# Gated linear attention kept query by query, in the order of its recurrence

## The chip, the cores and the metric

One core of one Trainium2 chip runs the whole program as a single launch. The metric is the device time of that launch in microseconds; smaller is better. TensorE does the matrix products (PE in the profile, PEld for its weight loads), VectorE is DVE, ScalarE is ACT, GpSimd is POOL, and SyncE (SP) issues the transfers. On-chip memory is SBUF; matmul results land in PSUM (`ps`, eight banks of 512 columns of f32).

## The reference, cut to what matters

The program is one layer of a perceiver: cross attention of 32 x 64 queries on 1601 context rows, then gated linear attention with a feed-forward part, then a slot router. The change touches the gated linear attention alone. For an input `x` of shape (32, 64, 128) the first axis is its time (32 steps) and the second is its batch (64 queries), since the reference swaps them:

```python
xb = jnp.swapaxes(rmsnorm(x, scale1), 0, 1)          # 64 queries, 32 steps, 128 channels
q, k, v = xb @ wq.T, xb @ wk.T, xb @ wv.T            # 16 heads of 8
alpha = sigmoid((silu(xb @ wg1.T + bg1) @ wg2.T + bg2) / 16)
S = alpha_t[..., None] * S + k_t[..., :, None] * v_t[..., None, :]     # 32 steps
o_t = einsum('bhk,bhkv->bhv', q_t, S)
o = layernorm_per_head(o)
out = (o * silu(xb @ wog.T + bog)) @ wo.T
x = x + swapaxes(out, 0, 1)
```

What is computed does not change, only the order in which the 2048 columns (tokens) lie in memory.

## The kernel before

Activations lie with the 128 channels on the partitions and the 2048 tokens as columns; `slot(k)` is the k-th stretch of 2048 f32 columns of one large buffer, `chunk(buf, c)` its c-th quarter of 512 columns, and `NC` is 4. Each engine runs a list of instructions written out by hand; the order between engines is set by semaphores (`wait_ge`, `then_inc`), and nothing plans it at build time.

The columns come in token order: column 64 t + q holds step t of query q, so that a query's steps lie 64 columns apart. The recurrence of one value channel v is one instruction of DVE, a scan over all 2048 columns (L1182) of decay (`slot(7)`) and the products of keys and values (`slot(9 + v % 2)`). It needs the 32 steps of a query side by side (column 32 q + t, called query order below), and a decay of 0 at each query's first step (L1167).

Before, the projections (`gemm`, L640) read `slot(3)` in token order, and their results stay in token order. The turn into query order is made by whoever writes the scan's inputs: ACT's sigmoid (L1026) writes the decay with a step of 32 columns, and the key-value products (L1174) are written with a step of 32 columns too. The turn back is made by whoever reads the scan's result: `query_state` (L630), which multiplies by the queries and reads the scanned state with a step of 32 columns. For each v, three quarters of it run on POOL (L793) and one on DVE (L1187). All records of `query_state` carry line L630, those of `gemm` L640.

On PE the order is: norm2 and the first RMS norm (`spread_back`, L233), then six projections of four matmuls each (values, queries, keys, two for the gates, and the output gate), which share the two halves of PSUM. One f32 matmul of 512 columns is two records in the trace. Then for each v the spread of the values over a head's rows (`pe_values_out`, L654) and the sum over heads (`pe_head_sum`, L665). The projection of values starts on quarter c as soon as DVE has written quarter c of `slot(3)` (L304). After the eight steps v follow a layer norm per head (`normo`), the product with the output gate (L1191), and the output projection (`gemm` with `g_wo`), which starts on quarter c once that quarter is gated; DVE adds its result to the input (L1195), and the second RMS norm follows (L320 to L331). POOL adds the result to X meanwhile (L796) and then fills a buffer with zeros (L799).

The loop over v on DVE is, for each v: four key-value products, the scan (L1182), the last quarter of `query_state`. On POOL it is: wait for scan v, then quarters 0, 1 and 2 of `query_state`.

Of the kernel before, what the change touches and what calls it, by code (L numbers as in the profile page):

```python
# [16 lines left out]
ALU = mybir.AluOpType  # L17
# [3 lines left out]
P = 128  # L21
# [70 lines left out]
def perceiver(nc, x_t, ctx_t, w_a, w_b, out_t):  # L92
    with ExitStack() as stack:
# [20 lines left out]
        def w(name):  # L114
            a, col, rows, cols = WHERE[name]
            return (WA, WB)[a][0:rows, col:col + cols]
# [6 lines left out]
        def slot(k, n=1):  # L123
            return arena[:, k * TOK:(k + n) * TOK]

        def chunk(buf, c):
            return buf[:, c * CH:(c + 1) * CH]
# [495 lines left out]

        def by_query(buf):

            return buf.rearrange("p (b t) -> p t b", t=B)

        def query_state(engine, v, c):

            return engine.tensor_tensor(chunk(QS[v % 2], c).rearrange("p (t b) -> p t b", b=NQ),  # L630
                                        chunk(slot(4), c).rearrange("p (t b) -> p t b", b=NQ),
                                        by_query(slot(11 + v % 2))[:, 8 * c:8 * c + 8, :], ALU.mult)

        def gemm(pe, weight, src, banks, done, ready=None, free=None, c0=0, rows=P):
            for c in range(NC):
                if ready is not None:
                    pe.wait_ge(*(ready(c) if callable(ready) else (s[ready], c + 1)))
                if free is not None:
                    pe.wait_ge(s[free], c + 1)
                PE.matmul(ps[0:rows, banks + c, :], weight, chunk(src, c), start=True, stop=True)\  # L640
                    .then_inc(s[done], 1)

# [164 lines left out]
        def _(pe):  # L807
# [46 lines left out]

            gemm(pe, w("g_wv"), slot(3), 4, "v_ps", ready=lambda c: (s["rms_ready"], c + 1))
            gemm(pe, w("g_wq"), slot(3), 0, "gq_ps")
            gemm(pe, w("g_wk"), slot(3), 4, "gk_ps", ready=lambda c: (s["gla_step"], 3 + 3 * c))
            gemm(pe, w("g_wg1"), slot(3), 0, "g1_ps", free="gq")
            gemm(pe, w("g_wog"), slot(3), 4, "og_ps", free="gk")
            gemm(pe, w("g_wg2"), slot(2), 0, "g2_ps", ready="g1", free="g1")  # L860
# [9 lines left out]
            norm_pe(pe, "normo", lambda c: pe.wait_ge(s["o"], c + 1))  # L870
            gemm(pe, w("g_wo"), slot(9), 4, "wo_ps", ready="gated")
            rms2_pe(pe)
# [116 lines left out]
        def _(act):  # L989
# [34 lines left out]
            for c in range(NC):  # L1024
                act.wait_ge(s["g2_ps"], c + 1)
                A.activation(by_query(slot(7))[:, 8 * c:8 * c + 8, :],  # L1026
                             ps[:, c, :].rearrange("p (t b) -> p t b", b=NQ), ACT.Sigmoid,
                             bias=bg2_scaled, scale=1.0 / 16.0).then_inc(s["decay"], 1)
# [57 lines left out]
        def _(dve):  # L1086
# [79 lines left out]

            V.memset(slot(7).rearrange("p (b t) -> p b t", t=B)[:, :, 0:1], 0.0).then_inc(s["gla_step"], 1)  # L1167
            dve.wait_ge(s["gla_step"], 3 + 3 * NC)
            for v in range(D):
                for c in range(NC):  # L1170
                    dve.wait_ge(s["vv_ps"], NC * v + c + 1)
                    if v >= 2:
                        dve.wait_ge(s["scan"], v - 1)
                    V.tensor_tensor(by_query(slot(9 + v % 2))[:, 8 * c:8 * c + 8, :],  # L1174
                                    ps[:, c, :].rearrange("p (t b) -> p t b", b=NQ),
                                    chunk(slot(5), c).rearrange("p (t b) -> p t b", b=NQ), ALU.mult)\
                        .then_inc(s["kv"], 1)
# [235 lines left out]
```

## Time and profile before

| what | value |
|---|---|
| median of three runs | 971.94 us (971.88 to 975.69) |
| the profiled execution | 971.03 us, its span 969.2 us |
| PE busy | 857.2 us (88%) |
| ACT busy | 514.4 us (53%) |
| DVE busy | 487.6 us (50%) |
| POOL busy | 91.9 us (9%) |

The span is the time from the first to the last instruction of the profiled execution; the time of an execution is 1.8 us longer. A matmul's end in the trace is modelled, and PE's busy share is not its share of peak. The gated linear attention takes the stretch from about 669 to 795 us of the span, that is about an eighth of it; the first 650 us are the cross attention, which the change leaves alone.

### The profile page before, as it was taken

To read this page: it belongs to the slowest core of one execution; us is meant where nothing else is said; L and a number is where in the kernel's file an instruction comes from. 1 tells how busy PE (TensorE), PEld (TensorE's weight loads), DVE (VectorE), ACT (ScalarE), POOL (GpSimd) and SP (SyncE) were. 2 spreads that over 40 slices of the span, in tenths; PEclk is the share of its full clock that TensorE was granted. 3 is DMA by queue.
4 is the path that set the end of the run, shared out by engine and by line. 5 is a ranking of instruction groups with operands and counts; after the bars stand their busy time and mean duration, and the time that the engine had idled before them with its cause. 6 is when DMAs were issued, how large, how long until landed. Compare 5 with 4: busy or idle time off the path is not lost.

```text
span 969.2 us, 29763 instructions
## 1 busy us (share of the span) xinstructions
PE 857.2 (88%) x12430; PEld 594.4 (61%) x12430; DVE 487.6 (50%) x788; ACT 514.4 (53%) x571; POOL 91.9 (9%) x70
## 2 busy tenths in 40 slices
PE   6559999999999999999999999969675679976977
PEld 4345776777777777777777777746221245456366
DVE  4504445345345345345445445228499754354564
ACT  1136776777777777777777777833400041241622
POOL 2000000000000000000000000000055520000000
PEclk9669999999999999999999999989888799997989
DMA  7698677886887786786786786400200000000001
GB/s 201 111 270 199 160 171 155 179 178 153 176 178 156 173 182 155 173 182 156 172 182 156 171 185 154 103 3 1 65 0 1 1 1 0 1 1 0 1 1 44
DMA packets 88692, 110.29 MB, mean 114 GB/s; under 512 B 10192, under 2 KB 83920, under 8 KB 88272
## 3 DMA queue, kind: packets, MB, share of 16 engines
q1 hardware_dynamic: 88528, 108.73, 49.6%
q10 hardware_dynamic: 128, 1.05, 0.9%
q8 instruction: 27, 0.44, 0.2%
q14 instruction: 9, 0.07, 0.0%
HBM read 79.83 MB, written 28.33 MB: 112 GB/s over the span
## 4 chain that ended last, share of the span: by engine, by line
PE 72%; DVE 14%; DMA 6%; issue 3%; SPq 3%; ACT 1%; DVEq 0%; ACTq 0%
PE PS L428 20%; PE PS L460 11%; PE PS L341 11%; PE PS L348 10%; DVE arena L1182 4%; PE PS L233 3%; DMA k_turn<-arena 3%; DVE arena L1174 3%; PE PS L403 3%; PE PS L640 2%; DMA arena<-ctx_t 2%; SPq L379 2%; PE PS L241 2%; PE PS L220 2%; PE PS L880 1%
## 5 line engine op out<-in xcount | busy, mean ns | idle before, releaser
L497 ACT ACTIVATE arena<-PS 128x1024 f32<-128x1024 f32 (+1 forms) x416 | 402.5, 1021 | 174.4 <-PE PS L460 173.8
L428 PE MATMUL PS<-arena 128*32 128x128 f32 x6656 | 226.4, 276 | 0.0
L428 PEld LDWEIGHTS PS<-arena 128*32 128x32 f32 x6656 | 170.3, 109 | 63.1 <-ACT arena L497 44.6
L395 DVE COPY arena<-PS 128x512 f32<-128x512 f32 (+1 forms) x128 | 74.1, 589 | 210.0 <-PE PS L348 210.0
L460 PE MATMUL PS<-arena 64*128 64x128 f16 (+1 forms) x3328 | 135.6, 219 | 21.1 <-issue 18.5
L460 PEld LDWEIGHTS PS<-arena 64*128 64x128 f16 (+1 forms) x3328 | 97.9, 97 | 64.0 <-issue 49.5
L357 DVE TENSOR_SCALAR arena<-PS,WA 128x512 f16<-128x512 f32 (+1 forms) x128 | 81.0, 633 | 100.7 <-PE PS L341 100.7
L341 PE MATMUL PS<-arena,WA 96*128 96x512 f32 (+1 forms) x256 | 119.2, 571 | 10.8 <-DMA arena<-ctx_t 10.2
L348 PE MATMUL PS<-WA,arena 96*128 96x128 f32 (+1 forms) x832 | 123.4, 291 | 1.6 <-DVE QT L1107 1.6
L348 PEld LDWEIGHTS PS<-WA,arena 96*128 96x128 f32 (+1 forms) x832 | 100.6, 190 | 14.0 <-DVE QT L1107 2.5
L409 POOL TENSOR_TENSOR arena<-arena,WA 128x512 f16<-128x512 f32 x32 | 33.3, 1043 | 571.8 <-PE PS L428 519.7
L359 DVE SCALAR_TENSOR_TENSOR arena<-PS,WA,arena 128x512 f16<-128x512 f32 (+1 forms) x128 | 81.4, 636 | 4.5
L341 PEld LDWEIGHTS PS<-arena,WA 96*128 96x128 f32 x256 | 42.7, 197 | 42.8 <-issue 25.8
L1031 ACT COPY arena<-PS 128x512 f32<-128x512 f32 x4 | 2.2, 587 | 83.0 <-PE PS L665 83.0
L640 PE MATMUL PS<-arena,WB 128*128 128x512 f32 x96 | 42.9, 596 | 2.0 <-DVE arena L1191 1.4
L1182 DVE TENSOR_TENSOR_SCAN arena<-arena 128x2048 f32<-128x2048 f32 x8 | 39.3, 4912 | 0.3
L233 PE MATMUL PS<-stat,back 128*128 128x128 f32 x224 | 28.2, 288 | 10.9 <-DVE stat L273 5.5
L665 PE MATMUL PS<-arena,WB 128*128 128x512 f32 x32 | 23.3, 865 | 15.7 <-DVE arena L630 15.4
L233 PEld LDWEIGHTS PS<-stat,back 128*128 128x128 f32 x224 | 27.1, 202 | 12.3 <-DVE stat L273 6.4
L665 PE MATMUL PS<-AT,WB 128*128 128x512 f32 x32 | 22.2, 823 | 14.0 <-DVE AT L630 13.0
L403 PE MATMUL PS<-arena,WB 128*128 128x128 f32 x256 | 33.7, 274 | 0.5 <-DVE arena L533 0.5
L640 PEld LDWEIGHTS PS<-arena,WB 128*128 128x128 f32 x96 | 17.7, 190 | 23.7 <-issue 18.1
(182 smaller groups left out, 696.6 us busy)
## 6 DMA issues: line engine op xcount, KB each, us to landing
arena<-k_turn SPq DMA_DIRECT2D x256, 128.0 KB, 3.5
arena<-ctx_t SPq DMA_DIRECT2D x32, 600.4 KB, 5.5
arena<-k_turn SPq DMA_DIRECT2D x128, 144.2 KB, 4.0
k_turn<-arena SPq DMA_DIRECT2D x128, 128.0 KB, 3.0
k_turn<-arena SPq DMA_DIRECT2D x64, 144.2 KB, 2.9
WB<-w_b SPq DMA_DIRECT2D x1, 4106.5 KB, 27.4
arena<-arena SPq DMA_DIRECT2D x12, 128.0 KB, 2.4
X<-x_t SPq DMA_DIRECT2D x1, 1024.0 KB, 7.2
```

The costliest lines, as they stand in the source:

```text
L233: mm = PE.matmul(ps[:, bank, k * n:(k + 1) * n], matrix[:, at:at + P], stats[:, 0:n], start=True, stop=True)
L341: return PE.matmul(ps[:, bank, 0:n], w("x_wk"), ctx_sb[u][:, k0:k0 + n], start=True, stop=True)
L348: mm = PE.matmul(ps[0:n, bank, o:o + P], ctx_sb[u][:, k0:k0 + n], w("x_wv"), start=True, stop=True)
L357: V.tensor_scalar(hi, ps[:, bank, 0:n], bias("x_bk"), None, ALU.add).then_inc(s["k_high"], 1)
L359: V.scalar_tensor_tensor(lo, ps[:, bank, 0:n], bias("x_bk"), hi, ALU.add, ALU.subtract)\
L395: return V.tensor_copy(v_sb[u][0:rows, 4 * g:4 * g + n, :, 0:16], ps[0:rows, bank, 0:n * P].rearrange("p (n h m) -> p n h m", n=n, h=PAIRS))
L403: mm = PE.matmul(ps[:, bank, at:at + width], w(("sel_num", "sel_den")[k])[:, i * P:(i + 1) * P], o[:, i * width:(i + 1) * width], start=(i ...
L428: mm = PE.matmul(ps[32 * c:32 * c + 32, 4 + u, r * P:(r + 1) * P], v_sb[u][0:rows, i, h, :], p_sb[buf][0:rows, h * P:(h + 1) * P], start=( ...
L460: mm = PE.matmul(ps[0:rows, 2 * par + half, g * P:(g + 1) * P], k_stack[u][part, g, k0:k0 + rows], q_bd[u][part, g, :, :].rearrange("p e q ...
L497: A.activation(p_sb[P_RING[NB * u + i]][0:rows, :].rearrange("p (a n) -> p a n", a=2), ps[0:rows, 2 * par:2 * par + 2, :], ACT.Exp).then_i ...
L640: PE.matmul(ps[0:rows, banks + c, :], weight, chunk(src, c), start=True, stop=True)\
L1182: V.tensor_tensor_scan(slot(11 + v % 2), slot(7), slot(9 + v % 2), 0.0, ALU.mult, ALU.add)\
```

## The change

The projections of values, queries, keys, of the first gate layer and of the output gate now read `slot(3)` with a step of 64 columns (`queries`): 16 queries a matmul, 32 steps each. All that follows lies in query order, up to the output projection, which reads the gated result with a step of 32 columns (`batches`) and so puts its output back in token order. The sigmoid, the key-value products and `query_state` work on plain quarters. As a quarter of the queries needs all quarters of the tokens, the two projections at the ends wait for all four quarters before their first matmul.

```diff
-        def by_query(buf):
-
-            return buf.rearrange("p (b t) -> p t b", t=B)
+        def queries(buf, c):
+
+            n = NQ // NC
+            return buf.rearrange("p (b t) -> p t b", t=NQ)[:, n * c:n * c + n, :]
+
+        def batches(buf, c):
+
+            n = B // NC
+            return buf.rearrange("p (t b) -> p b t", b=B)[:, n * c:n * c + n, :]
...
-            return engine.tensor_tensor(chunk(QS[v % 2], c).rearrange("p (t b) -> p t b", b=NQ),
-                                        chunk(slot(4), c).rearrange("p (t b) -> p t b", b=NQ),
-                                        by_query(slot(11 + v % 2))[:, 8 * c:8 * c + 8, :], ALU.mult)
-
-        def gemm(pe, weight, src, banks, done, ready=None, free=None, c0=0, rows=P):
-            for c in range(NC):
-                if ready is not None:
+            return engine.tensor_tensor(chunk(QS[v % 2], c), chunk(slot(4), c), chunk(slot(11 + v % 2), c), ALU.mult)
+
+        def gemm(pe, weight, src, banks, done, ready=None, free=None, part=chunk):
+
+            if ready is not None and part is not chunk:
+                pe.wait_ge(s[ready], NC)
+            for c in range(NC):
+                if ready is not None and part is chunk:
                     pe.wait_ge(*(ready(c) if callable(ready) else (s[ready], c + 1)))
                 if free is not None:
                     pe.wait_ge(s[free], c + 1)
-                PE.matmul(ps[0:rows, banks + c, :], weight, chunk(src, c), start=True, stop=True)\
-                    .then_inc(s[done], 1)
+                rows, out = part(src, c), ps[:, banks + c, :]
+                if part is not chunk:
+                    out = out.rearrange("p (a b) -> p a b", b=rows.shape[2])
+                PE.matmul(out, weight, rows, start=True, stop=True).then_inc(s[done], 1)
...
-            gemm(pe, w("g_wv"), slot(3), 4, "v_ps", ready=lambda c: (s["rms_ready"], c + 1))
-            gemm(pe, w("g_wq"), slot(3), 0, "gq_ps")
-            gemm(pe, w("g_wk"), slot(3), 4, "gk_ps", ready=lambda c: (s["gla_step"], 3 + 3 * c))
-            gemm(pe, w("g_wg1"), slot(3), 0, "g1_ps", free="gq")
-            gemm(pe, w("g_wog"), slot(3), 4, "og_ps", free="gk")
+            gemm(pe, w("g_wv"), slot(3), 4, "v_ps", ready="rms_ready", part=queries)
+            gemm(pe, w("g_wq"), slot(3), 0, "gq_ps", part=queries)
+            for c in range(NC):
+                pe.wait_ge(s["gla_step"], 3 + 3 * c)
+                PE.matmul(ps[:, 4 + c, :].rearrange("p (t b) -> p t b", b=B), w("g_wk"), queries(slot(3), c),
+                          start=True, stop=True).then_inc(s["gk_ps"], 1)
+            gemm(pe, w("g_wg1"), slot(3), 0, "g1_ps", free="gq", part=queries)
+            gemm(pe, w("g_wog"), slot(3), 4, "og_ps", free="gk", part=queries)
             gemm(pe, w("g_wg2"), slot(2), 0, "g2_ps", ready="g1", free="g1")
...
-            gemm(pe, w("g_wo"), slot(9), 4, "wo_ps", ready="gated")
+            gemm(pe, w("g_wo"), slot(9), 4, "wo_ps", ready="gated", part=batches)
...
-                A.activation(by_query(slot(7))[:, 8 * c:8 * c + 8, :],
-                             ps[:, c, :].rearrange("p (t b) -> p t b", b=NQ), ACT.Sigmoid,
+                A.activation(chunk(slot(7), c), ps[:, c, :], ACT.Sigmoid,
                              bias=bg2_scaled, scale=1.0 / 16.0).then_inc(s["decay"], 1)
...
-            V.memset(slot(7).rearrange("p (b t) -> p b t", t=B)[:, :, 0:1], 0.0).then_inc(s["gla_step"], 1)
+            V.memset(slot(7).rearrange("p (t b) -> p t b", b=B)[:, :, 0:1], 0.0).then_inc(s["gla_step"], 1)
...
-                    V.tensor_tensor(by_query(slot(9 + v % 2))[:, 8 * c:8 * c + 8, :],
-                                    ps[:, c, :].rearrange("p (t b) -> p t b", b=NQ),
-                                    chunk(slot(5), c).rearrange("p (t b) -> p t b", b=NQ), ALU.mult)\
+                    V.tensor_tensor(chunk(slot(9 + v % 2), c), ps[:, c, :], chunk(slot(5), c), ALU.mult)\
                         .then_inc(s["kv"], 1)
```

The memset touches the same columns as before; only its names differ.

## Rows read from the trace of the kernel before

**Rows 1.** The page's chain that ended last, shares of the span by line.
```profile
PE PS L428 20%; PE PS L460 11%; PE PS L341 11%; PE PS L348 10%; DVE arena L1182 4%; PE PS L233 3%; DMA k_turn<-arena 3%; DVE arena L1174 3%; PE PS L403 3%; PE PS L640 2%; DMA arena<-ctx_t 2%; SPq L379 2%; PE PS L241 2%; PE PS L220 2%; PE PS L880 1%
```
**Rows 2.** Timeline, 655 to 712 us: start, us, engine, line, operation, count, idle before.
```profile
666.22 3.43 DVE L304 SCALAR_TENSOR_TENSOR arena<-arena,WB,PS 128x512 f32<-128x512 f32 x4
668.69 20.77 PE L640 MATMUL PS<-arena,WB 128*128 128x512 f32 x48
...
677.64 7.57 SPq L763 DMA_DIRECT2D arena<-arena  x12
...
688.26 3.80 ACT L1026 ACTIVATE arena<-PS,small 128x512 f32<-128x512 f32 x4
...
692.17 0.11 DVE L1167 MEMSET arena<- 128x64 f32 x1 [12.17 <-ACT arena L1026]
692.32 3.62 DVE L1174 TENSOR_TENSOR arena<-PS,arena 128x512 f32<-128x512 f32 x4
...
695.97 4.43 DVE L1182 TENSOR_TENSOR_SCAN arena<-arena 128x2048 f32<-128x2048 f32 x1
```
**Rows 3.** Timeline of one step v of the loop, 710 to 720 us.
```profile
710.17 1.03 DVE L630 TENSOR_TENSOR AT<-arena 128x512 f32<-128x512 f32 x1
710.22 5.38 POOL L630 TENSOR_TENSOR AT<-arena 128x512 f32<-128x512 f32 x3 [4.36 <-DVE arena L1182]
711.12 3.75 DVE L1174 TENSOR_TENSOR arena<-PS,arena 128x512 f32<-128x512 f32 x4
711.25 1.13 PE L665 MATMUL PS<-AT,WB 128*128 128x512 f32 x2 [2.44 <-DVE AT L630]
...
714.90 4.98 DVE L1182 TENSOR_TENSOR_SCAN arena<-arena 128x2048 f32<-128x2048 f32 x1
715.13 1.03 PE L654 MATMUL PS<-arena,spread 96*128 96x512 bf16 x4
```
**Rows 4.** One line's instructions, ns min/median/max, first and last start.
```profile
L1182 DVE TENSOR_TENSOR_SCAN arena<-arena x8: 4426/4978/5010, 696.0 to 763.5; 128x2048 f32<-128x2048 f32 x8
L630 POOL TENSOR_TENSOR arena<-arena x12: 1506/1522/2426, 700.5 to 762.7; 128x512 f32<-128x512 f32 x12
L796 POOL TENSOR_TENSOR X<-X,arena x4: 1252/1258/1273, 793.6 to 797.3; 128x512 f32<-128x512 f32 x4
```
**Rows 5.** Groups by line and form, DVE, 740 to 870 us: busy us, mean ns.
```profile
L1174 DVE TENSOR_TENSOR arena<-PS,arena 128x512 f32<-128x512 f32 x12 | 11.2, 1051 | 0.0
...
L278 DVE TENSOR_TENSOR arena<-arena,PS 128x512 f32<-128x512 f32 x8 | 5.5, 688 | 5.3 <-PE PS L233 5.3
...
L1191 DVE TENSOR_TENSOR arena<-arena 128x512 f32<-128x512 f32 x4 | 2.5, 685 | 0.0
```
**Rows 6.** The same for ACT, 655 to 969 us.
```profile
L1026 ACT ACTIVATE arena<-PS,small 128x512 f32<-128x512 f32 x4 | 3.8, 1102 | 0.0
...
L1022 ACT ACTIVATE arena<-PS,WB 128x512 f32<-128x512 f32 x4 | 2.7, 687 | 0.7 <-PE PS L640 0.7
```
**Rows 7.** Windows: stretch, us, then PE, PEld, DVE, ACT, POOL busy, PE's granted clock, DMA.
```profile
668.69:689.46 20.77, 20.77 (x50) 8.94 (x48) 10.17 (x18) 13.94 (x20) 0.00 (x0) 1.00 0.34 76
768.50:776.20 7.70, 6.55 (x9) 2.80 (x10) 1.06 (x2) 1.18 (x3) 5.32 (x3) 0.56 0.00 0
```
**Rows 8.** Timeline, 763 to 806 us: end of the loop, output projection, second RMS norm.
```profile
768.57 1.02 DVE L630 TENSOR_TENSOR AT<-arena 128x512 f32<-128x512 f32 x1
...
769.65 6.50 PE L665 MATMUL PS<-AT,WB 128*128 128x512 f32 x8 [3.74 <-DVE AT L630]
...
776.19 1.07 ACT L1031 COPY arena<-PS 128x512 f32<-128x512 f32 x2 [0.43 <-PE PS L665]
...
790.48 2.49 DVE L1191 TENSOR_TENSOR arena<-arena 128x512 f32<-128x512 f32 x4
...
791.22 3.70 PE L640 MATMUL PS<-arena,WB 128*128 128x512 f32 x8 [1.38 <-DVE arena L1191]
...
793.65 4.95 POOL L796 TENSOR_TENSOR X<-X,arena 128x512 f32<-128x512 f32 x4 [19.72 <-DVE arena L1195]
...
794.96 0.69 DVE L1195 TENSOR_TENSOR arena<-arena,PS 128x512 f32<-128x512 f32 x1 [0.17 <-PE PS L640]
...
797.77 2.65 DVE L326 TENSOR_SCALAR stat<-stat 128x128 f32<-128x128 f32 x1 [2.12 <-ACT stat L322]
798.54 1.79 POOL L799 MEMSET arena<- 128x2048 f32 x1
```

## The prediction

> **What bounds the kernel now.** I read the chain that ended last first. It is PE for most of the span, through the cross attention; the stretch of the change is in it with the scan (L1182, 4%), the key-value products (L1174, 3%) and the projections (L640, 2%) [rows 1]. So the stretch lies wholly on the path that sets the end, and I take it apart in time order.
>
> First, the projections. DVE writes the four quarters of `slot(3)` until 669.65; PE starts on the first at 668.69 and then streams 48 records without a gap, at full clock [rows 2, 7]. That is 20.77 / 48 = 0.433 us for a record of 512 columns, 0.866 us for a matmul. PE ends at 689.46, but ACT's four sigmoids end at 692.06, and DVE sat idle 12.17 us for them [rows 2]. PE bounds the stage; ACT adds 2.6 us at its end.
>
> Second, the loop. From the end of scan 0 (695.97 + 4.43 = 700.40) to that of scan 7 (L630 follows it at 768.57) there are seven steps of 9.74 us [rows 2, 8]. DVE is busy all through: 1.03 for its quarter of `query_state`, products until 714.87, scan until 719.88 [rows 3]. But there is a second bound behind it. The first scan, with POOL idle, takes 4.43 us, and the later ones 4.98 [rows 2, 4]. POOL's three instructions reach to 715.60, that is 0.70 into the scan that started at 714.90; it is 0.55 longer than the first [rows 3, 4]. And POOL's first instruction of a step is long: the three take 5.38 together, and two take 1.52 each, so the first has 2.4; it starts while DVE's L630 runs, and ends 1.5 after that ends. So a DVE instruction with two SBUF operands and a POOL instruction take turns: in a step DVE's L630 (1.03), three of POOL at about 1.5, and the scan (4.43, less some 0.2 by which POOL's recorded end lies behind its hold) give 1.03 + 4.5 + 4.2 = 9.7, the step as measured. The products (L1174), with one operand in PSUM, run beside POOL.
>
> The Trainium skill, "SBUF — State Buffer", Who interferes with whom, says just this: VectorE with two SBUF inputs and a GpSimd instruction that reads SBUF exclude each other, and the second waits for the first to end. The trace agrees, with 4.43 against 4.98 us.
>
> **The change, part by part.**
>
> *The sigmoid and the products become contiguous.* Stepped, four sigmoids span 3.80 with 1.10 each, so they start every (3.80 - 1.10) / 3 = 0.90 us; stepped products start every (3.75 - 1.05) / 3 = 0.90 [rows 3, 5, 6]. Contiguous, DVE's instruction of this size takes 0.69 and starts every (2.49 - 0.69) / 3 = 0.60 [rows 5, 8]; ACT's takes 0.69 with a bias [rows 6]. So the four products before scan 0 take 0.69 + 3 x 0.60 = 2.5 instead of 3.65 (692.32 to 695.97): -1.1 us. The sigmoids keep up with PE: the last ends 0.7 behind PE's last record instead of 2.6 behind: -1.9 us.
>
> *The loop.* DVE alone would now need 0.60 + 2.5 + 4.43 + 0.1 for waits = 7.6 us a step. The turns bound it sooner: 0.69 for DVE's L630, three of POOL, the scan 4.2 to 4.4. POOL's contiguous product of this size takes 1.26 (L796), stepped 1.52 [rows 4]. That gives 0.69 + 3 x 1.26 + 4.2 = 8.65 us, whichever of scan and POOL's third instruction comes first, since what is put behind the scan is paid at the next step's L630. Seven steps: 7 x (9.74 - 8.65) = -7.6 us. Bounds: 7.6 a step if POOL's third no longer gets in the way (-15), 9.35 if POOL gains nothing (-2.7). I take 8.65, as L796 is the same operation with contiguous operands. The sums over heads and the values' spread stay hidden: after the last scan the sums run at the lower clock (0.56 granted, mostly the lower level, 1.2 GHz) and need 6.50 for eight records from DVE's L630 on [rows 7, 8]; that tail is shorter only by L630's 0.34. The loop and its ends give -1.1 - 7.6 - 0.3 = -9.0.
>
> *The waits for all quarters.* PE's first projection starts when the fourth L304 ends, 669.70 instead of 668.69: +1.0. Behind that wait on PE stands nothing else that could run. The output projection starts at 792.97 + 0.05 = 793.0 (end of the fourth L1191) instead of 791.22: +1.8 [rows 8]. The DMAs of the value parts (L763), which follow the first projection, have over 10 us of cover.
>
> *The stepped streams on PE.* Twenty matmuls (40 records) read with a step of 64 columns, four (8 records) with 32. No row of before shows a stepped stream into PE. Lower bound: nothing, 0.433 a record. Not below: the columns are as many. Upper bound: the stepped instruction of DVE whole, 1.05 for 512 columns, +0.62 a record. What do the rows say between? DVE and ACT have contiguous intervals of their own, 0.60 and 0.48 (two ACT copies of 0.59 span 1.07 [rows 8]), yet both come to 0.90 when one operand steps by 128 bytes. Two engines of different speeds with one stepped interval speak for a limit in SBUF and not in them: at most 0.90 / 512 = 1.76 ns an element, rather less since each has a fixed part. PE takes a contiguous column every 0.433 / 512 = 0.85 ns, about half of that, so it has no slack in which to hide it. I take 0.86 a record, twice the contiguous one and within 0.04 of 0.90: +0.43 x 40 = +17.1 us for the projections. The stream is PE's, PE bounds the stage, so all of it is on the path.
>
> The Trainium skill, "Advanced Engine Details and Errata", SBUF Cachelines, says that SBUF is read in lines of 16 bytes and that an access pattern needs at least two hits on a line to hide the memory's latency. Here each column would touch a new line, in the old kernel's stepped DVE and ACT operands too, where the trace agrees (1.05 against 0.69, 1.10 against 0.69 us); for PE no row of before can show it.
>
> *The output projection, stepped.* Eight records at 0.86 take 6.9 instead of 3.70, so its end moves by 1.8 + 3.2 = +5.0. Some comes back. The first instruction of the second RMS norm (L326) takes 2.65 and ends at 800.42, 0.09 after POOL's memset ended (798.54 + 1.79) [rows 8]: it waits for POOL. With the quarters 1.7 apart, POOL keeps up: after the last L1195 it has one L796 (1.25) and the memset (1.8), 3.1 us, where before 4.7 passed (795.65 to 800.33). -1.6, so +3.4.
>
> **The sum**, against the profiled execution (971.0, span 969.2): projections +1.0 + 17.1 - 1.9 = +16.2; loop -9.0; output projection +3.4; together +10.6, 981.6. The median shown is 0.9 above the profiled execution, which makes 982.5; I say 982.
>
> **The rivals.**
>
> *A: a stepped stream costs PE nothing.* It ends on the other side. For it: the rows bound the stepped interval of DVE and ACT only, and the limit may be theirs, a delay that a stream into PE would not see. Against: the one interval of two engines. Then the projections give +1.0 - 1.9 = -0.9, the loop -9.0, the output projection +1.8 (its quarters are as far apart as before, and POOL's memset as late): -8.1, 963.8. It turns at a stepped record of 0.60 us: with 48 records, 8.1 / 48 = 0.17 above 0.433.
>
> *B: stepped streams cost PE twice, and POOL's turns matter less than I think.* The step falls to 7.6: -15 instead of -7.6, so +3.2, 975. For it: only a recorded overlap of 0.7 us speaks for the exclusion in the scan. Against: the sum of turns meets the 9.74, as does the late L326. A half-priced stepped stream (0.65 a record, +8.6 and +1.7 for the output) comes out near it too, at about +1.
>
> *C: POOL's product is no faster*, since its 1.52 has another cause. The step is 9.35: 987. For it: POOL's L796 adds and writes X, another place. Against: same shape and operands' kind.
>
> *D: the step of 256 bytes is worse than one of 128*, up to 1.05 a record: 40 x 0.19 = +7.6, 989. No row speaks for it or against.
>
> **How the numbers follow.** Forecast (double price, step about 8.65) 0.55; A 0.25; B and half prices 0.12; C 0.05; D 0.03. What this kernel's measurements can tell from no change is about 0.5%, 4.9 us. Faster is A: 0.25. Within is B, less its ends, and a little of the forecast: 0.13. Slower is the forecast, C and D: 0.62. To leave out no more than two in ten the range must reach A: 961 to 987. The likeliest case's own range is 976 to 987.
>
> **What would show it.** The records of L640 in the first five projections: 0.86 us each if I am right, 0.43 if A; those from `slot(2)` (the second gate layer) stay at 0.43 in either case. PE's stretch of projections ends 18 us later relative to the last L304. L1174 at 0.69, L1026 at 0.69, DVE's L630 at 0.69, POOL's at 1.26 with one long. Scans stay above 4.43 where they meet POOL. Steps of 8.65. L326 below 1.5 us. The prediction is wrong if L640 stays at 0.43, and its size is wrong if the step is outside 8.3 to 9.0.

## The result, and the profile after

The changed kernel takes 984.07 us (median of six runs, 980.38 to 987.48); the kernel before, with three runs more, 974.27 us (971.88 to 976.33). The ratio is 1.010, 95% interval 1.0077 to 1.0122: some 10 us slower. The forecast was 982, and +10.6 for the difference.

The profiled execution of the changed kernel took 984.29 us, with a span of 982.5. From its page: the chain that ended last.

```profile
PE PS L428 17%; PE PS L341 10%; PE PS L460 10%; PE PS L348 9%; SPq L379 5%; DVE arena L1191 4%; PE PS L650 4%; DMA k_turn<-arena 4%; DMA arena<-ctx_t 4%; PE PS L233 3%; PE PS L403 2%; DVE arena L1185 2%; PE PS L241 2%; PE PS L220 2%; PE PS L892 1%
```

The projections (L650 now, L640 before) hold 4% of the span instead of 2%, the products (L1185, before L1174) 2% instead of 3% [rows 1]. The timeline of the changed kernel from the first RMS norm to the first scan (start, us, engine, line, operation, count, idle before):

```profile
668.14 3.43 DVE L304 SCALAR_TENSOR_TENSOR arena<-arena,WB,PS 128x512 f32<-128x512 f32 x4
671.62 14.00 PE L650 MATMUL PS<-arena,WB 128*128 128x512 f32 x16 [0.84 <-DVE arena L304]
...
685.44 7.05 PE L868 MATMUL PS<-arena,WB 128*128 128x512 f32 x8
...
692.32 17.36 PE L650 MATMUL PS<-arena,WB 128*128 128x512 f32 x24
...
707.19 1.28 ACT L1038 ACT_TABLE_LOAD   x1 [0.22 <-PE PS L650]
708.49 2.42 ACT L1038 ACTIVATE arena<-PS,small 128x512 f32<-128x512 f32 x4
...
711.03 0.11 DVE L1178 MEMSET arena<- 128x64 f32 x1 [17.80 <-ACT arena L1038]
711.17 2.48 DVE L1185 TENSOR_TENSOR arena<-PS,arena 128x512 f32<-128x512 f32 x4
...
713.69 4.43 DVE L1191 TENSOR_TENSOR_SCAN arena<-arena 128x2048 f32<-128x2048 f32 x1
```

Against [rows 2]: 24 matmuls took 20.77 us; now the first eight take (685.44 - 671.62) = 13.82, 1.73 each, and the four of the keys (L868) 6.88, 1.72 each. From the first L304 to the memset it is 42.89 us instead of 25.95, +16.9. The granted clock in 671.6 to 707.6 is 1.00 as before, so it isn't the clock. The four products take 2.48 instead of 3.62.

One step of the loop, changed kernel:

```profile
735.33 0.69 DVE L636 TENSOR_TENSOR arena<-arena 128x512 f32<-128x512 f32 x1
735.37 4.23 POOL L636 TENSOR_TENSOR arena<-arena 128x512 f32<-128x512 f32 x3 [4.36 <-DVE arena L1191]
735.94 2.48 DVE L1185 TENSOR_TENSOR arena<-PS,arena 128x512 f32<-128x512 f32 x4
736.08 4.80 PE L674 MATMUL PS<-arena,WB 128*128 128x512 f32 x6 [3.38 <-DVE arena L636]
738.45 5.43 DVE L1191 TENSOR_TENSOR_SCAN arena<-arena 128x2048 f32<-128x2048 f32 x1
```

Against [rows 3]: DVE's quarter 0.69 for 1.03, POOL's three 4.23 for 5.38, the products 2.48 for 3.75. The scan, which nobody changed, takes 5.43 for 4.98: it starts sooner after POOL began (3.08 us against 4.68) and so meets more of POOL's third. The step is 8.59 us for 9.74.

The output projection and the second RMS norm, changed kernel:

```profile
800.08 2.49 DVE L1200 TENSOR_TENSOR arena<-arena 128x512 f32<-128x512 f32 x4
802.62 7.22 PE L650 MATMUL PS<-arena,WB 128*128 128x512 f32 x8 [3.19 <-DVE arena L1200]
...
812.68 1.05 DVE L326 TENSOR_SCALAR stat<-stat 128x128 f32<-128x128 f32 x1 [2.12 <-ACT stat L322]
```

7.22 us stand for 3.70, and L326 fell from 2.65 to 1.05 us [rows 8].

In stages, from rows as those above, in us. The first cut is the first L270 of the norm ahead of the attention (`norm2`), a place that no kernel changes; the step is the mean from the start of scan 0 to that of scan 7; the head norm is the first L270 of `normo`.

| profiled execution | ahead of the cut | to the memset | to scan 0 | 7 steps | scan 7 to head norm | to the end of L326 | rest |
|---|---|---|---|---|---|---|---|
| before | 654.96 | 37.21 | 3.80 | 7 x 9.65 | 13.52 | 23.38 | 168.8 |
| changed | 656.88 | 54.15 | 2.66 | 7 x 8.44 | 13.84 | 27.09 | 168.8 |
| difference | +1.9 | +16.9 | -1.1 | -8.4 | +0.3 | +3.7 | 0 |

Behind the cut the difference is +11.4 us. The 1.9 ahead of it lie in the cross attention, which is the same in both. A second pair of traces, below, gives +10.6. (An execution's first interval between scans has no third POOL instruction in its way, hence 8.44 and 9.65 here and 8.59 and 9.74 for the steps behind it.)

### The profile page after: what moved, and what is told of

Its sections match the earlier page's. It is cut to its first block, busy times and chain, and to the rows that moved or that the text cites. A ratio compares the mean times of both kernels' runs of the same rounds, so it can differ in the third digit from the quotient of the medians.

```text
span 982.5 us, 29763 instructions
## 1 busy us (share of the span) xinstructions
PE 874.8 (89%) x12430; PEld 594.8 (61%) x12430; DVE 476.9 (49%) x788; ACT 513.2 (52%) x571; POOL 83.0 (8%) x70
## 3 DMA queue, kind: packets, MB, share of 16 engines
q10 hardware_dynamic: 128, 1.05, 0.9%
## 4 chain that ended last, share of the span: by engine, by line
PE 69%; DVE 12%; DMA 7%; SPq 5%; issue 4%; ACT 1%; DVEq 0%; ACTq 0%
PE PS L428 17%; PE PS L341 10%; PE PS L460 10%; PE PS L348 9%; SPq L379 5%; DVE arena L1191 4%; PE PS L650 4%; DMA k_turn<-arena 4%; DMA arena<-ctx_t 4%; PE PS L233 3%; PE PS L403 2%; DVE arena L1185 2%; PE PS L241 2%; PE PS L220 2%; PE PS L892 1%
## 5 line engine op out<-in xcount | busy, mean ns | idle before, releaser
L341 PE MATMUL PS<-arena,WA 96*128 96x512 f32 (+1 forms) x256 | 116.7, 560 | 11.4 <-DMA arena<-ctx_t 9.8
L650 PE MATMUL PS<-arena,WB 128*128 128x512 f32 x88 | 57.0, 800 | 4.6 <-DVE arena L1200 3.2
L1191 DVE TENSOR_TENSOR_SCAN arena<-arena 128x2048 f32<-128x2048 f32 x8 | 42.5, 5308 | 0.3
L650 PEld LDWEIGHTS PS<-arena,WB 128*128 128x128 f32 x88 | 17.3, 203 | 39.9 <-issue 32.8
L674 PE MATMUL PS<-arena,WB 128*128 128x512 f32 x32 | 23.5, 865 | 14.7 <-DVE arena L636 14.7
L403 PEld LDWEIGHTS PS<-arena,WB 128*128 128x128 f32 x256 | 31.0, 191 | 0.8 <-DVE arena L533 0.8
```

Of the source, the lines that this page charges most:

```text
L341: return PE.matmul(ps[:, bank, 0:n], w("x_wk"), ctx_sb[u][:, k0:k0 + n], start=True, stop=True)
L403: mm = PE.matmul(ps[:, bank, at:at + width], w(("sel_num", "sel_den")[k])[:, i * P:(i + 1) * P], o[:, i * width:(i + 1) * width], start=(i ...
L650: PE.matmul(out, weight, rows, start=True, stop=True).then_inc(s[done], 1)
L1191: V.tensor_tensor_scan(slot(11 + v % 2), slot(7), slot(9 + v % 2), 0.0, ALU.mult, ALU.add)\
```

## The experiments

### Does a stepped stream cost PE twice? The step alone

`pe_steps_only` is the kernel before, whose projections read their own quarter with a step:

```diff
+        def stepped(step):
+            return lambda buf, c: chunk(buf, c).rearrange("p (t q) -> p q t", q=step)
-            gemm(pe, w("g_wq"), slot(3), 0, "gq_ps")
+            gemm(pe, w("g_wq"), slot(3), 0, "gq_ps", part=stepped(NQ))
```

(and so for all five). 

> The kernel before, in which the five projections read their own quarter of slot(3) with a step of 64 columns (8 columns a run) and keep every wait as it was; the columns of their results come in another order, so the output is not the reference's. Theory (SBUF gives a stream that steps over its lines one column every 1.67 ns, PE asks for one every 0.85): the 40 records of these projections take 0.86 us instead of 0.43, the stage ends 17.1 us later, nothing else moves: +17 us against the kernel before. Rival (the long records of the changed kernel come from the waits for all quarters, or from runs that cross the quarters): records of 0.43 us and no change. In between, if the length of a run matters.

Measured: ratio 1.0183 (1.0157 to 1.0208), 991.75 against 973.46 us, +18. Its timeline has the 48 records, of which 40 are stepped and 8 plain:

```profile
672.04 38.26 PE L647 MATMUL PS<-arena,WB 128*128 128x512 f32 x48
```

38.26 against 20.77 us [rows 2] is +17.5 for 40 records, 0.44 each. No wait differs, the runs are of 8 columns instead of 32, and PE still writes its result to PSUM without a step. So the price is that of the stepped read, and it is about the whole loss in the projections. The rival falls.

### What are the changed kernel's gains without the stepped streams?

`plain_streams` is the changed kernel with `queries` and `batches` cut from plain quarters:

```diff
-            return buf.rearrange("p (b t) -> p t b", t=NQ)[:, n * c:n * c + n, :]
+            return chunk(buf, c).rearrange("p (q t) -> p q t", t=B)
```

> The changed kernel, in which the five projections and the output projection read plain quarters (columns in another order, so the output is not the reference's), with the waits for all quarters kept. It takes the stepped streams' price alone out of the changed kernel. Theory: projections +1.0 - 1.9, loop -9.2, output projection +1.8: 8.3 us below the kernel before and about 19 to 20 below the changed one. Rival (part of the changed kernel's loss is elsewhere, or the loop's gain hangs on the stepped streams): less than 15 us below the changed one.

Measured: 0.9907 (0.9889 to 0.9924), 964.41 us, 9 us below the kernel before and 19.7 below the changed one's median. To the memset it takes 36.95 us, against 54.15 in the changed kernel and 37.21 before. Its steps start 8.44 us apart as in the changed kernel. So the loop's gain doesn't hang on who pays for the turn. Its plain output projection, behind the same wait, is not back at the 3.70 us of before, which the next experiment takes up:

```profile
781.90 6.63 PE L648 MATMUL PS<-arena,WB 128*128 128x512 f32 x8 [3.19 <-DVE arena L1198]
```

### The waits for all quarters

`waits_only` and `waits_repeat` are the same kernel, the one before with two waits moved:

```diff
-            gemm(pe, w("g_wv"), slot(3), 4, "v_ps", ready=lambda c: (s["rms_ready"], c + 1))
+            gemm(pe, w("g_wv"), slot(3), 4, "v_ps", ready=lambda c: (s["rms_ready"], NC))
-            gemm(pe, w("g_wo"), slot(9), 4, "wo_ps", ready="gated")
+            gemm(pe, w("g_wo"), slot(9), 4, "wo_ps", ready=lambda c: (s["gated"], NC))
```

> The kernel before, in which the first and the output projection wait for all four quarters, as in the changed kernel; nothing else differs. Theory: +1.0 us at the first projection and +1.8 us at the output projection, +2.8 in all. Rival: the clock of PE falls in the longer pauses and adds to it, over +4.

> The kernel with the waits for all quarters alone once more. Its trace accounts for +2.2 us from the first changed instruction to the end, while its times lay 4.4 above (2.4 to 6.3). If the trace is right, +2 to +3; if something that one trace doesn't show is at work, again over +4.

Measured: 1.0045 (1.0025 to 1.0065) and 1.0055 (1.0037 to 1.0073), +4.4 and +5.4 us by these ratios; the medians lie 4.7 and 6.3 apart. My +2.8, and the +2 to +3 of the repetition, were too small. The rival about the clock was right at one of the two places, in one of the two traces. The projections give what was expected: 38.33 us to the memset for 37.21, +1.1. The output projection did not do the same in the two traces. The same eight plain records in `waits_only`, then in `waits_repeat`:

```profile
794.90 3.70 PE L640 MATMUL PS<-arena,WB 128*128 128x512 f32 x8 [3.19 <-DVE arena L1191]
```
```profile
798.83 6.58 PE L640 MATMUL PS<-arena,WB 128*128 128x512 f32 x8 [3.19 <-DVE arena L1191]
```

The granted clock over these stretches was 1.00 in the first and 0.56 in the second, that is mostly the lower level, 1.2 GHz. Ahead of both PE had sat idle for the same 3.19 us. From the head norm to the end of L326 it was 24.71 and 26.60 us, against 23.38 before: +1.3 and +3.2. So the second wait costs 1.3 when the clock holds and 3.2 when it falls, and the whole change behind the cut is +2.2 in one trace and +4.0 in the other. The measured +4.4 and +5.4 lie 2.2 and 1.4 above these; part of that is the stretch ahead of the cut (see below), and I can't account for the rest.

### Which step costs, and what does it cost?

`step_sweep` gives each projection a step of its own (2, 4, 8, 16, 128 columns), and the bf16 matmuls of the values' spread one for each v:

```diff
+            gemm(pe, w("g_wq"), slot(3), 0, "gq_ps", part=stepped(4))
+                step = (1, 2, 4, 8, 16, 32, 64, 128)[v]
-                          chunk(v_stack[v // 2], c), start=True, stop=True)
+                          chunk(v_stack[v // 2], c).rearrange("p (b a) -> p a b", a=step), start=True, stop=True)
```

> The kernel before, in which the five projections read their own quarter with steps of 2, 4, 8, 16 and 128 f32 columns (8, 16, 32, 64, 512 bytes; values, queries, keys, first gate layer, output gate), and the spreads of the values (bf16) read theirs with steps of 1, 2, 4, 8, 16, 32, 64 and 128 columns (2 to 256 bytes) for v = 0 to 7. Columns come in another order, so the output is not the reference's. Theory (two columns must fall into the same 16 bytes for full speed): step 2 keeps 0.43 us a record, steps 4, 8, 16 and 128 all take 0.86. For bf16 steps 1, 2 and 4 are free and from 8 on a matmul takes 0.86 us whatever PE's clock, four times the 0.21 of full clock. Rival 1 (a run must be contiguous): step 2 takes 0.86 already. Rival 2 (banks of the memory): 128 columns take longer than 4. Rival 3 (the limit is one f32 pass of PE, not the memory): stepped bf16 takes 0.43 at most.

The evacuations follow the matmuls one by one, so their starts give the interval: ACT's for the values (step 2), the queries (4) and the first gate layer (16), each the third and fourth of its group.

```profile
672.89 0.58 ACT L1021 CAST arena<-PS 128x512 bf16<-128x512 f32 x1 [0.32 <-PE PS L647]
673.79 0.58 ACT L1021 CAST arena<-PS 128x512 bf16<-128x512 f32 x1 [0.32 <-PE PS L647]
...
679.19 0.58 ACT L1024 COPY arena<-PS 128x512 f32<-128x512 f32 x1 [1.22 <-PE PS L647]
680.99 0.58 ACT L1024 COPY arena<-PS 128x512 f32<-128x512 f32 x1 [1.22 <-PE PS L647]
...
693.48 0.69 ACT L1027 ACTIVATE arena<-PS,WB 128x512 f32<-128x512 f32 x1 [1.03 <-PE PS L647]
695.20 0.69 ACT L1027 ACTIVATE arena<-PS,WB 128x512 f32<-128x512 f32 x1 [1.03 <-PE PS L647]
```

Step 2: 0.90 us a matmul (0.86 plain). Step 4: 1.80. Step 16: 1.72. By the same rows step 8 gives 1.84 (L1172, DVE) and step 128 gives 1.74 (L1031, ACT). So two f32 columns in 16 bytes keep the speed, one does not, and it hardly matters how far the next one lies. Nor does the length of a run matter: it is 128 columns at step 4 and 4 columns at step 128. PE's granted clock is 1.00 over all of these. Rival 1 falls with step 2, rival 2 with step 128. All of this is one execution.

For bf16, four matmuls each, with steps of 4, 8 and 128 columns:

```profile
722.40 1.97 PE L661 MATMUL PS<-arena,spread 96*128 96x512 bf16 x4
...
732.23 3.76 PE L661 MATMUL PS<-arena,spread 96*128 96x512 bf16 x4
...
770.62 3.62 PE L661 MATMUL PS<-arena,spread 96*128 96x512 bf16 x4
```

One such instruction's record is 1.03 us (the median), so from step 8 on they start (3.76 - 1.03) / 3 = 0.91 and (3.62 - 1.03) / 3 = 0.86 us apart: the price of an f32 record, though half the bytes. Rival 3 falls: the limit isn't one of f32 alone. But step 4 was expected to be free and isn't. Four take 1.97 us at a granted clock of 1.00, where four plain ones take 1.03 [rows 3]: about half speed. Two bf16 columns share 16 bytes there. All rows fit one price, an estimate from them: some 1.7 ns for every 16 bytes newly touched (0.86 us for 512). Two f32 columns a line then come every 0.85 ns, as PE asks for them; two bf16 columns do so too, but PE would take them in about half of that. The bf16 step of 2 fell on matmuls that wait one by one for DVE and tells nothing.

The Trainium skill, "Advanced Engine Details and Errata", SBUF Cachelines, asks for at least two hits on a 16-byte line to absorb the latency. The trace agrees for f32 (0.90 against 1.80 us); for bf16 two hits gave only half speed (1.97 against 1.03 us for four), and there the measurement decides.

### Do scan and POOL take turns?

`two_on_pool` is the changed kernel with a quarter moved from POOL to DVE:

```diff
-QS_POOL = NC - 1
+QS_POOL = NC - 2
-                query_state(V, v, NC - 1).then_inc(s["qs_dve"], 1)
+                for c in (NC - 1, NC - 2):
+                    query_state(V, v, c).then_inc(s["qs_dve"], 1)
```

> The changed kernel with two quarters of query_state on POOL and two on DVE (three and one before), PE's order of the sums adapted; same output. Theory (scan and POOL take turns, and a scan's excess over 4.43 us is only the wait for POOL's last instruction): DVE's two quarters 1.3 and products 2.5 end with POOL's second at 3.8 after the scan, so the scan is back at about 4.43 and a step takes 8.25 to 8.3 instead of 8.59: 2 us below the changed kernel. Rival (POOL slows DVE whenever both are at work on SBUF, by a share): the scan keeps its 5.4, and a step takes 0.6 more, 9.2: 4 us above.

Measured: 990.43 us, 1.0153 times before (1.0133 to 1.0173), 6 us above the changed kernel. My number, 8.25 to 8.3 us a step, was wrong; it is 9.25, as the rival said. But the rival's reason isn't what the rows show:

```profile
731.24 2.36 DVE L636 TENSOR_TENSOR AT<-arena 128x512 f32<-128x512 f32 x2
731.28 3.45 POOL L636 TENSOR_TENSOR AT<-arena 128x512 f32<-128x512 f32 x2 [5.81 <-DVE arena L1191]
...
733.52 2.47 DVE L1185 TENSOR_TENSOR arena<-PS,arena 128x512 f32<-128x512 f32 x4
736.03 4.42 DVE L1191 TENSOR_TENSOR_SCAN arena<-arena 128x2048 f32<-128x2048 f32 x1
```

The scan is back at 4.42, as the turns have it, and the products are unslowed. What grew is DVE's pair: 2.36 us for two instructions of 0.69. The second waits for POOL's first, and POOL's second then waits for it. I had applied the turns to the scan and forgotten them for the two quarters. One line of the group tells it (ns min/median/max):

```profile
L636 DVE TENSOR_TENSOR AT<-arena x8: 691/1222/1753, 731.2 to 787.3; 128x512 f32<-128x512 f32 x8
```

Half of them take 0.69 us and half about 1.75. The Trainium skill, "SBUF — State Buffer", Who interferes with whom, calls the ports that DVE and GpSimd share an exclusive lock, for which a DVE instruction with two SBUF inputs contends with a GpSimd one that reads SBUF; the trace agrees, with 1.75 = 0.69 and 1.06 of waiting.

### Versions that put the turn elsewhere

`turn_elsewhere` leaves every stream of PE plain. DVE's L304 writes `slot(3)` in query order; ACT writes the output gate and the sums over heads back in token order, so that the output projection can go quarter by quarter again:

```diff
-                V.scalar_tensor_tensor(chunk(slot(3), c), chunk(slot(1), c), bias("scale1"), ps[:, 4 + c, :],
+                V.scalar_tensor_tensor(slot(3).rearrange("p (q t) -> p t q", t=B)[:, n * c:n * c + n, :], ...
-                A.activation(chunk(slot(8), c), ps[:, 4 + c, :], ACT.Silu, ...
+                A.activation(queries(slot(8), c), ps[:, 4 + c, :].rearrange("p (q t) -> p q t", t=B), ACT.Silu, ...
-                A.copy(chunk(slot(6), c), ps[:, 4 + c, :]).then_inc(s["o"], 1)
+                A.copy(queries(slot(6), c), ps[:, 4 + c, :].rearrange("p (q t) -> p q t", t=B)).then_inc(s["o"], 1)
-            norm_pe(pe, "normo", lambda c: pe.wait_ge(s["o"], c + 1))
+            norm_pe(pe, "normo", lambda c: pe.wait_ge(s["o"], NC))
```

> The changed kernel with the turns moved off PE: DVE's four L304 write slot(3) in query order with a step, all projections read plain quarters, ACT writes the output gate and the four sums over heads back in token order with a step, and the output projection goes quarter by quarter as before. Same output as the reference. Theory: stepped writes of DVE and ACT cost 0.3 to 0.4 us an instruction, and only those at the ends of a stage are seen: L304 +1.5 on the first projection, -1.9 at the sigmoids, +0.7 behind the output gate, loop -9.2, head norm +1.1, output projection 0: 7.8 us below the kernel before. Rival: a step of 64 columns on DVE or ACT costs more than one of 32, over 1.3 us an instruction, and the gain is below 5 us.

Measured: 0.9913 (0.9884 to 0.9943), 965.42 us, 8 below the kernel before, as expected; behind the cut its trace shows 6.1 of them, as the end of the loop costs more than I had put down. To the memset it takes 37.77 us (before 37.21), so the stepped writes of DVE and ACT are almost hidden. From the start of scan 7 to the head norm it loses 2.7 (16.22 for 13.52), of which 0.4 is the longer scan: PE waits 1.96 us for the last of ACT's stepped copies, and then runs the head norm's first matmuls in 5.40 us for 3.60. Up to the end of L326 it loses another 0.9 (24.30 for 23.38).

`split_only` gives two of these four copies to DVE, which is idle there:

```diff
-            for c in range(NC):
+            for c in (3, 1):
                 act.wait_ge(s["osum_ps"], summed(D - 1, c))
...
+            for c in (0, 2):
+                dve.wait_ge(s["osum_ps"], summed(D - 1, c))
+                V.tensor_copy(queries(slot(6), c), ps[:, 4 + c, :].rearrange("p (q t) -> p q t", t=B))
```

> The kernel with the turns on DVE's and ACT's writes (three quarters of query_state on POOL), in which DVE takes two of the four stepped copies of the sums over heads from ACT. Same output. Theory: the copies at the end of the loop run two abreast, the head norm starts 0.5 to 1 us sooner than with ACT alone (8.0 us below the kernel before there): 9 us below before. Rival (PE's clock at that place sets more than the copies do): no difference from ACT alone.

Measured: 0.9912 (0.9893 to 0.9932), 963.98 us. In the trace the wait falls from 1.96 to 1.10 us and the head norm starts 1.7 sooner, but by the times it can't be told from ACT alone: inconclusive.

`turn_and_split` has such shared copies too, and `two_on_pool`'s two quarters on DVE (its expectation was written before that run had shown its 9.25).

> The kernel with the turns on DVE's and ACT's writes (projections on plain quarters), with two quarters of query_state on each of POOL and DVE, and the four stepped copies of the sums over heads shared between ACT and DVE. Same output as the reference. Theory: 7.9 us below the kernel before by the first, 2 more by the second, 1 more by the third: 11 us below before, and below every kernel so far. Rival (PE's clock falls in the longer pauses and takes the gain back behind the loop): 8 or less.

Measured: 0.9945 (0.9929 to 0.9961), 970.07 us: 5 below before, not 11. Its steps are 9.25 us apart; both the second term and the sum fell with the reasoning of `two_on_pool`. The rival's clock isn't the main cause: of the 6 us that are missing, 7 x (9.25 - 8.44) = 5.7 are the loop's.

`late_quarter` is `split_only` with two quarters on DVE, the second of them behind the products, where POOL has ended:

```diff
+            def late_quarter(v):
+                if v >= 2:
+                    dve.wait_ge(s["osum_ps"], summed(v - 2, NC - 2))
+                query_state(V, v, NC - 2).then_inc(s["qs_dve"], 1)
...
                     V.tensor_tensor(chunk(slot(9 + v % 2), c), ps[:, c, :], chunk(slot(5), c), ALU.mult)
+                if v >= 1:
+                    late_quarter(v - 1)
                 dve.wait_ge(s["kv"], NC * (v + 1))
```

> The same with two quarters of query_state on DVE, the second of them behind the four products, when POOL has finished its two. Theory (turns are taken by instructions with two SBUF operands, and products with one run free): DVE 0.7, products 2.5, second quarter 0.6 without a wait, scan 4.43: 8.25 to 8.3 us a step, against 8.59 with three on POOL and 9.25 with the two of DVE back to back; seven steps make 2.2 us, so 11 us below the kernel before. Rival (POOL's second ends later than the products, or the products are slowed too): 8.6 or more a step, 9 us or less below before.

Measured: 0.9871 (0.9853 to 0.9888), 960.68 us, 11.7 below the kernel before and the best of all. One step:

```profile
715.10 0.69 DVE L639 TENSOR_TENSOR arena<-arena 128x512 f32<-128x512 f32 x1
715.15 3.00 POOL L639 TENSOR_TENSOR arena<-arena 128x512 f32<-128x512 f32 x2 [5.03 <-DVE arena L1199]
715.71 2.48 DVE L1191 TENSOR_TENSOR arena<-PS,arena 128x512 f32<-128x512 f32 x4
...
718.11 0.68 DVE L639 TENSOR_TENSOR arena<-arena 128x512 f32<-128x512 f32 x1
718.71 4.41 DVE L1199 TENSOR_TENSOR_SCAN arena<-arena 128x2048 f32<-128x2048 f32 x1
```

The same work as in `two_on_pool` and `turn_and_split` in another order: 8.05 us a step for 9.25. It is 0.2 less than expected, as I had added record lengths, where DVE's starts lie 0.61, 2.40, 0.60 and 4.44 apart. POOL's two end at 718.15, just as DVE's second begins, and nothing of DVE's waits. That settles the turns: it is not how much POOL and DVE do at once, but which instructions meet.

### The same two kernels once more

> The kernel before, once more, for its trace. In the traces so far the first changed instruction's neighbour (the first L304) starts at 666.2 us in the kernel before and between 668.1 and 672.0 in the others, though nothing ahead of it differs. If that is spread from execution to execution, it starts later here too, at 667 to 672, and the stretch from there to the end stays at 303.0 us within 1. If it comes from the changes, it is again at 666.

> The changed kernel once more, for its trace. The stretch from the first L304 to the end was 314.4 us. The output projection's stepped records should start every 0.86 us whatever clock they meet; from L304 to the end 314.4 within 1.

Measured: the first L304 starts at 667.50 us in the kernel before and at 669.21 in the changed one; from there to the end it is 302.5 and 313.1 us. For the first the expectation held. For the second it is 1.3 less than in its first trace, which misses the 1 that I had allowed; 0.7 of that is the end of the loop (13.10 for 13.84) and 0.5 lies behind L326. The output projection took 7.21 us again, at a granted clock of 0.61 instead of 0.79. Behind the cut the two are 313.8 and 324.4 us, +10.6. Ahead of the cut the executions of all kernels lie between 654.1 (`late_quarter`) and 661.2 (`turn_and_split`): a spread of 7 us in a part that none of them changes. Between two traces of the same kernel this part differs by 1.3 us (before), 1.1 (changed) and 3.4 (the waits), what follows it by 0.5, 1.3 and 1.8.

## Why the prediction was right or wrong, point by point

**The stepped record: right, and shown.** 0.86 us was forecast, 0.86 measured (13.82 / 16), and the step alone is enough for it. Rival A (no price), half prices and rival D (256 bytes worse than 128) are refuted; a matmul takes 1.72 us at 256 bytes and, in the output projection, 1.71 at 128. The inference from DVE and ACT, two engines with one stepped interval of 0.90, held for PE.

**The start of the projections: right.** The first starts 3.48 us after the first L304 instead of 2.47: +1.0, as forecast.

**The end of the sigmoids: missed, by 0.5.** I had the last sigmoid end 0.7 behind PE. ACT first loads a function table (1.28 us) when the second gate's first matmul is done, and the four sigmoids start at 708.49, in 2.42 us: the last ends 1.2 behind PE's last record (692.32 + 17.36 = 709.68). So the -1.9 was -1.4. With +17.3 for the stepped stream (38.06 us for 20.77) instead of +17.1, the stage is +16.9 instead of +16.2. What I had not looked at was the load in ACT's own queue.

**The products ahead of the first scan: right**, -1.1 and -1.1.

**The loop: right in its mechanism, its gain a little small.** 8.65 a step forecast, 8.59 measured between the ends of scans: -8.0 instead of -7.6. POOL's product is at 1.27 (forecast 1.26), DVE's quarter at 0.69, the scan at 5.43 because it waits for POOL's third. Rival C (POOL gains nothing) is refuted, and so is the 7.6 us step of rival B. The turns have been shown by `two_on_pool` and `late_quarter` together.

**The tail of the loop: not shown.** -0.3 forecast. From the end of scan 7 to the head norm it is -0.1 in one pair of traces (8.41 for 8.51 us) and -1.0 in the other (7.67 for 8.69); the table's +0.3 counts from the scan's start and holds the 0.4 by which scan 7 is longer.

**The output projection: the sum right, what it puts down to the step not shown.** +3.4 forecast, +3.7 measured. The wait gave its +1.8: from the head norm to the projection's start it is 15.98 us instead of 14.18, in both traces of the changed kernel and both of the waits alone. From that start to the end of L326 it is 9.20 us before and 11.11 changed. I gave +3.2 of it to the step, against plain records at full clock, 0.43 us. But with the same wait and plain records this stretch takes 8.72 us where the clock holds (`waits_only`) and 10.62 where it falls (`waits_repeat`, `plain_streams`). So taking the step away would give back 2.4 us in the one case and 0.5 in the other. In the changed kernel the granted clock over the eight records was 0.79 in one trace and 0.61 in the other; what plain ones would have taken there stays open. The failed step is the base that I took the price from: the clock behind a longer pause was no term of the sum. The sum holds all the same, as the stepped records kept 0.86 us whatever the clock, which I had not foreseen.

What comes back at L326 (2.65 to 1.05) was forecast at -1.6 and is -1.6, and its cause holds: in every trace of these runs, 14 in all, this instruction (L329 where an edit moves it) ends 0.07 to 0.09 us behind POOL's memset, though it takes from 1.05 to 2.66 us.

**The total.** The terms behind the cut sum to +11.4 and +10.6 in the two pairs of traces, against +10.6 forecast. The medians differ by 9.8. With a part ahead of the cut that varies by several us, the closeness of the medians proves less than the single terms do.

## What to carry to other kernels

A stepped operand of 512 f32 columns takes about the same time on each of three engines here (0.86 us for a record of PE, 0.90 for DVE and ACT), so give the turn to the engine that waits anyway, and to the operand that is read or written once: here five projections, ten records a quarter, paid for what one write of `slot(3)` a quarter does. Before moving a step onto PE, count PE's columns against the columns of the writes it replaces, and see which of the two bounds its stage. Where DVE and POOL share a loop, list which instructions read two operands from SBUF and put DVE's other ones beside POOL: the same work in another order made a step 8.05 us instead of 9.25.

## What was not expected of the hardware

At the lower clock (a granted clock of 0.50) a stepped f32 stream costs PE next to nothing. DVE's additions follow the output projection's matmuls one by one; first two of `plain_streams` (plain records), then two of `after_again` (the changed kernel, stepped records):

```profile
785.72 0.69 DVE L1202 TENSOR_TENSOR arena<-arena,PS 128x512 f32<-128x512 f32 x1 [1.02 <-PE PS L648]
787.43 0.69 DVE L1202 TENSOR_TENSOR arena<-arena,PS 128x512 f32<-128x512 f32 x1 [1.02 <-PE PS L648]
...
806.76 0.69 DVE L1204 TENSOR_TENSOR arena<-arena,PS 128x512 f32<-128x512 f32 x1 [1.02 <-PE PS L650]
808.48 0.69 DVE L1204 TENSOR_TENSOR arena<-arena,PS 128x512 f32<-128x512 f32 x1 [1.03 <-PE PS L650]
```

A matmul takes 1.71 us plain and 1.72 stepped. In the first trace of the changed kernel the same two additions lie 1.72 us apart at a clock of 1.00, where a plain matmul takes 0.86. So the stepped records come every 0.86 us at either level.

For bf16 a step of 8 columns costs PE four times the plain stream (0.91 us against about 0.22 a matmul), one of 4 columns about twice, while an f32 step of 2 costs 5% (0.90 for 0.86).

The same wait of 3.19 us ahead of the same matmuls left PE's clock at 1.00 in one execution and at 0.56 in another. What decides between them stays open.

DVE's L326 reads one operand from SBUF and has no semaphore of POOL's to wait for, and still it ended 0.07 to 0.09 us behind POOL's memset in every trace. In the changed kernel it started while the memset was running (812.68 and 811.85 us), so it waited for an instruction of POOL that reads nothing from SBUF.
